# Splitting two feed-forwards' and narrow attention's weights one stage earlier

### What is the reference?

```python
# layer 0: 16 heads of 64
x = attn(ln(x, g1, b1), ln(x, g1, b1), Wq1, Wk1, Wv1, Wo1, bo1) + x
x = attn(ln(x, g2, b2), context, Wq2, Wk2, Wv2, Wo2, bo2) + x
h = ln(x, g3, b3) @ Wp + bp                  # 256 -> 2048
a, gate = split(h, 2)
x = a * gelu(gate) @ Wf + bf + x             # 1024 -> 256
# layer 1: 16 heads of 16
q, k, v = x @ Wq + bq, context @ Wk + bk, context @ Wv + bv
out = softmax(q k^T / 4) v @ Wo + bo
out = out + gelu(ln(out, ln_g, ln_b) @ W1 + b1) @ W2 + b2
x = x + out
```

### What does the change do?

- **Wp in two halves.** Two tiles `shared_w` (hi, lo) hold the first half of the value and of the gate columns of Wp. They are B's `wq` tiles, and are filled in B's last group, when the queries are all made: four ACT copies at steps m = 0 to 3 of its first batch (t = 12), four DVE subtractions at steps 6 to 9 of the group. The other half (`wp_rest`) is split in C's first group, at j = 0 and 1. Wf is still split at C's start.
- **Narrow attention's start in C.** A new class `NarrowStart`: POOL zeroes the slots at C's start; in C's last group PE transposes context 0 at j = 1, ACT and DVE split it at j = 2, Wk at j = 3, Wq at j = 3, 4 and 6, Wv at j = 6 and 7. SP loads context 1 once context 0 is turned. The normalisation of the last group moves from j = 2 to j = 1.
- **Value biases.** POOL's six copies move behind the first keys and queries; PE waits for them only at the values of the first two batches.
- **E's weights in D.** W1 is split into `shared_w` and W2's hi half is made in D's last group: ACT at t = 13 (W1) and t = 14 (W2), POOL's W1 subtractions at t = 15. Only W2's lo half is left at E's start.

The diff, cut:

```diff
+class NarrowStart:
...
+    def pool_zeros(self, pool):
+        for w in (self.wqh, self.wql):
+            self.nc.gpsimd.memset(f32(w[:, :, :].rearrange("p t n -> p (t n)")), 0.0).then_inc(self.zeroed, 1)
+        pool.wait_ge(self.zeroed, 2)
+        for w in (self.wkl, self.wvl):
+            self.nc.gpsimd.memset(f32(w[0:CR, 1, :]), 0.0).then_inc(self.zeroed, 1)
+        pool.wait_ge(self.zeroed, 4)
+
+    def sp_second(self, sp, c):
+        sp.wait_ge(self.turned, 1)
+        load_context(sp, self.k.ctx_raw, c, 1, self.second_in)
...
+    def act_step(self, act, j, banks):
+        nc, T = self.nc, self.T
+        if j == 2:
+            act.wait_ge(self.turned, 1)
+            nc.scalar.activation(T[:, 0, 0, :], banks[0][:, 0:SP], ACT.Copy).then_inc(self.c_hi, 1)
+            nc.scalar.activation(T[CR:128, 0, 2, :], banks[1][CR:128, 0:SP], ACT.Copy).then_inc(self.c_hi, 1)
+        if j == 3:
+            act.wait_ge(self.k.w_in["L1_xattn_Wk"], CONTEXT_LOADS)
+            nc.scalar.activation(self.wkh[:, :, :], self.raw["k"], ACT.Copy).then_inc(self.w_hi, 1)
+            act.wait_ge(self.k.w_in["L1_xattn_Wq"], 16)
+            act.wait_ge(self.zeroed, 4)
+        if j in (3, 6):
+            for s in range(2):
+                nc.scalar.activation(self.slots(self.wqh, j // 6, s), self.raw_slots(j // 6, s), ACT.Copy).then_inc(self.w_hi, 1)
+        if j == 6:
+            act.wait_ge(self.k.w_in["L1_xattn_Wv"], CONTEXT_LOADS)
+            nc.scalar.activation(self.wvh[:, :, :], self.raw["v"], ACT.Copy).then_inc(self.w_hi, 1)
...
@@ cross_attention, ACT @@
+                        if last and b == 0:
+                            to, at = next_columns(m)
+                            if m == 0:
+                                act.wait_ge(k.w_in["L0_xattn_Wp"], 16)
+                                act.wait_ge(q_mm, 2 * MT * NG)
+                            nc.scalar.activation(wqh[:, :, to], wp_raw[:, :, at], ACT.Copy).then_inc(wp_hi, 1)
@@ cross_attention, DVE, behind pt_evac(i) @@
+                        if last and 6 <= i % (GB * MT) < 10:
+                            n = i % (GB * MT) - 6
+                            to, at = next_columns(n)
+                            dve.wait_ge(wp_hi, n + 1)
+                            nc.vector.tensor_tensor(wql[:, :, to], wp_raw[:, :, at], f32(wqh[:, :, to]), ALU.subtract
+                                                    ).then_inc(wp_lo, 1)
@@ feed_forward, ACT @@
-            act.wait_ge(k.w_in[wp_name], 16)
-            for i, c in enumerate(parts):
-                nc.scalar.activation(wph[:, :, c], wp_raw[:, :, c], ACT.Copy).then_inc(w_hi, 1)
-            act.wait_ge(k.w_in[wf_name], 16)
-            nc.scalar.activation(wfh[:, :, :], wf_raw, ACT.Copy).then_inc(wf_hi, 1)
+            if gated:
+                act.wait_ge(k.w_in[wf_name], 16)
+                nc.scalar.activation(wfh[:, :, :], wf_raw, ACT.Copy).then_inc(wf_hi, 1)
...
+                    if g == 0 and j < 2 and gated:
+                        rest_weights(j)
+                    if gated and g == NG - 1:
+                        start.act_step(act, j, TB)
@@ feed_forward, DVE, behind hidden(g, j + 1) @@
+                    if g == 0 and j < 2 and gated:
+                        rest_weights(j)
                     if j == 0 and g:
                         x_update(g - 1)
-                    if g == NG - 1 and gated and j == 2:
+                    if gated and g == NG - 1:
+                        start.dve_step(dve, j, TB)
+                    if g == NG - 1 and gated and j == 1:
@@ feed_forward, PE @@
-            pe.wait_ge(w_lo, len(parts) // 2)
             product(0, 0)
...
+                    if j == 1 and gated and g == NG - 1:
+                        pe.wait_ge(x_done, 2 * g)
+                        start.pe_turn(pe, TB)
                     if j == HT // 2 - 1 and turns_tokens(g):
+                        if gated and g == NG - 1:
+                            pe.wait_ge(start.c_lo, 2)
@@ narrow_attention, POOL @@
-            pool.wait_ge(bv_in, 16)
-            for odd in range(2):
+
+            def value_biases(odd):
+                pool.wait_ge(bv_in, 16)
                 for s in range(NS):
                     nc.gpsimd.tensor_copy(v[:, odd, s, :, 1, :], bv[:, :, :]).then_inc(bv_set, 1)
...
                 queries_split(0, 0, 0, m)
+            value_biases(0)
+            value_biases(1)
...
+                        if g == NG - 1 and b == 3:
+                            c = slice(256 * m, 256 * (m + 1))
+                            pool.wait_ge(w1_hi, m + 1)
+                            nc.gpsimd.tensor_tensor(w1l[:, :, c], w1_raw[:, :, c], f32(w1h[:, :, c]), ALU.subtract
+                                                    ).then_inc(w1_lo, 1)
@@ narrow_attention, ACT, behind a step's exponentials @@
+                        if g == NG - 1 and b == 1:
+                            if m == 0:
+                                act.wait_ge(k.w_in["L1_xattn_W1"], 16)
+                            c = slice(256 * m, 256 * (m + 1))
+                            nc.scalar.activation(w1h[:, :, c], w1_raw[:, :, c], ACT.Copy).then_inc(w1_hi, 1)
+                        if g == NG - 1 and b == 2:
+                            if m == 0:
+                                act.wait_ge(k.w_in["L1_xattn_W2"], 16)
+                            c = slice(2 * m, 2 * m + 2)
+                            nc.scalar.activation(w2h[:, c, :], w2_raw[:, c, :], ACT.Copy).then_inc(w2_hi, 1)
@@ narrow_attention, PE @@
-            pe.wait_ge(w_lo, 1)
-            pe.wait_ge(c_lo, 2)
             keys(0, 0)
-            pe.wait_ge(ln.lo_done, KT)
-            pe.wait_ge(w_lo, 6)
             new_values(0, 0, OB[0:ST, 0:D])
...
-            pe.wait_ge(bv_set, 2 * NS)
...
                             pe.wait_ge(v_out, 2 * (t + 1))
+                            if t < 2:
+                                pe.wait_ge(bv_set, NS * (t + 1))
```

More of the change, by code:

```diff
@@ L1257, in _, with feed_forward @@
             project(1)
-def feed_forward(nc, k, a, nxt, p, gated, load_out, wp_raw, wf_raw, wp_name, wf_name, cols, src, gain, shift):
+def feed_forward(nc, k, a, nxt, p, gated, load_out, wp_raw, wf_raw, wp_name, wf_name, cols, src, gain, shift, first, out_hi=None, start=None):
     with ExitStack() as ctx:
@@ L1286, in feed_forward, with hidden_weights, rest_columns @@
         yT_done, y_turned, x_done = sem("yT_done"), sem("y_turned"), sem("x_done")
[L1287 to L1292, removed]
+        HALF = FF // 2
+        def hidden_weights(j, gate):
+            if not gated:
+                return first[0], first[1], 128 * j
+            hi, lo = first if j < HT // 2 else (rest_hi, rest_lo)
+            return hi, lo, 128 * (j % (HT // 2)) + HALF * gate
+        def rest_columns(half):
+            return slice(HALF * half, HALF * (half + 1)), slice(FF * half + HALF, FF * (half + 1))
         def turns_tokens(g):
@@ L1301, in _ @@
         def _(sp):
-            sp.wait_ge(w_hi, len(parts))
-            sp.wait_ge(w_lo, len(parts))
-            sp.wait_ge(wf_hi, 1)
+            if gated:
+                sp.wait_ge(w_hi, 2)
+                sp.wait_ge(w_lo, 2)
+                sp.wait_ge(wf_hi, 1)
             sp.wait_ge(wf_lo, 1)
@@ L1308, in _ @@
             if gated:
+                start.sp_second(sp, a["ctx_768"])
+                sp.wait_ge(start.w_lo, 6)
                 sp.wait_ge(ln.lo_done, (NG + 1) * KT)
@@ L1321, in _ @@
             ln.first_is_split(pool)
+            if gated:
+                start.pool_zeros(pool)
             for g in range(1, NG):
@@ L1379, in _, with rest_weights @@
             ln.first_is_ready(dve)
-            for i, c in enumerate(parts):
-                dve.wait_ge(w_hi, i + 1)
-                nc.vector.tensor_tensor(wpl[:, :, c], wp_raw[:, :, c], f32(wph[:, :, c]), ALU.subtract).then_inc(w_lo, 1)
-            dve.wait_ge(wf_hi, 1)
+            if gated:
+                dve.wait_ge(wf_hi, 1)
             nc.vector.tensor_tensor(wfl[:, :, :], wf_raw, f32(wfh[:, :, :]), ALU.subtract).then_inc(wf_lo, 1)
+            def rest_weights(half):
+                to, at = rest_columns(half)
+                dve.wait_ge(w_hi, half + 1)
+                nc.vector.tensor_tensor(rest_lo[:, :, to], wp_raw[:, :, at], f32(rest_hi[:, :, to]), ALU.subtract
+                                        ).then_inc(w_lo, 1)
             def hidden(g, j):
@@ L1444, in product @@
                 n = g * HT + j
-                for bank, at, used, done in ((AB, 128 * j, h_done, a_mm), (GBK, NW - FF + 128 * j, gelu_done, g_mm)):
+                for bank, gate, used, done in ((AB, 0, h_done, a_mm), (GBK, 1, gelu_done, g_mm)):
                     if done is a_mm and not gated:
@@ L1479, in _ @@
                 for j in range(HT):
-                    if g == 0 and j == HT // 2 - 1:
-                        pe.wait_ge(w_lo, len(parts))
+                    if g == 0 and j == HT // 2 - 1 and gated:
```

(5 more changed lines are left out.)

153 lines of the change are left out of this document (90 added, 63 removed).

### What did one profiled run look like?

How to read it: one execution, slowest core, us unless ns; L and a number is a source line. 1 busy time by engine, 2 the same in 40 slices (tenths; PEclk the granted TensorE clock), 3 DMA queues, 4 the chain that set the end, 5 groups by cost and what they waited for, 6 DMA issues and landing times. The chain is left out here.

```text
span 1491.8 us, 30487 instructions
## 1 busy us (share of the span) xinstructions
PE 1394.7 (93%) x12018; PEld 1181.3 (79%) x12018; DVE 930.8 (62%) x1745; ACT 867.9 (58%) x2421; POOL 361.5 (24%) x532
## 2 busy tenths in 40 slices
PE   6999999989999999999999998997899999998797
PEld 5787878767888888888888877997777777776687
DVE  3647473767766876777678764544566666676442
ACT  3646373756555565666566654443677767776454
POOL 1010010131211221112112200001565756564000
PEclk9999999999999999999999998998999999999899
DMA  9000000012000000000000002000100000000000
GB/s 253 13 1 1 1 2 1 2 32 98 9 9 9 9 9 9 9 11 14 2 14 11 2 1 86 1 0 13 30 18 9 17 17 18 17 10 2 1 25 25
DMA packets 25068, 30.27 MB, mean 20 GB/s; under 512 B 1408, under 2 KB 22880, under 8 KB 24672
## 3 DMA queue, kind: packets, MB, share of 16 engines
q1 hardware_dynamic: 24928, 28.33, 6.6%
HBM read 26.49 MB, written 1.84 MB: 19 GB/s over the span
## 5 line engine op out<-in xcount | busy, mean ns | idle before, releaser
L866 ACT ACTIVATE B_probs<-banks,B_neg_max 112x375 f32<-112x375 f32 x256 | 143.3, 573 | 110.6 <-DVE B_neg_max L986 110.6
L1802 DVE TENSOR_REDUCE D_neg_max<-banks 112x2 f32<-112x750 f32 x128 | 114.1, 934 | 84.4 <-PE banks L1936 84.4
L1706 ACT ACTIVATE D_probs<-banks,D_neg_max 112x375 f32<-112x375 f32 x256 | 143.2, 574 | 39.3 <-DVE D_neg_max L1802 39.3
L802 POOL TENSOR_TENSOR B_q_hi<-B_q_group,ones 128x224 fp32r<-128x224 f32 x64 | 38.0, 594 | 403.1 <-PE banks L1104 351.1
L986 DVE TENSOR_REDUCE B_neg_max<-banks 112x2 f32<-112x750 f32 x128 | 114.1, 933 | 25.1 <-PE banks L1104 23.7
L659 PE MATMUL banks<-B_ctxT,B_wk_hi 128*128 128x378 f32 x384 | 114.8, 353 | 3.8 <-DVE B_ctxT L711 2.2
L994 DVE TENSOR_SCALAR B_probs<-B_probs,B_rsums 112x375 f32<-112x375 f32 x256 | 104.5, 450 | 4.5
L1943 PE MATMUL banks<-ident,D_probs 112*126 112x112 f32 x768 | 97.0, 262 | 10.0 <-DVE D_probsT L1807 6.4
L659 PE MATMUL banks<-B_wv_hi,B_ctxT 128*126 128x512 f32 x288 | 105.9, 422 | 0.0
L1003 DVE TENSOR_TENSOR B_k_lo<-banks,B_k_hi 128x378 fp32r<-128x378 f32 x128 | 69.8, 548 | 53.4 <-ACT B_k_hi L880 53.4
L1127 PE MATMUL banks<-ident,B_probs 112*126 112x112 f32 x768 | 95.6, 260 | 6.6 <-DVE B_probs L994 5.3
(11 more groups left out here) (299 smaller groups left out, 3823.2 us busy)
## 6 DMA issues: line engine op xcount, KB each, us to landing
ctx<-in_ctx_dram SPq DMA_DIRECT2D x32, 189.0 KB
ctx<-in_ctx_dram SPq DMA_DIRECT2D x32, 92.2 KB
w_stage<-in_L_xattn_Wq_dram SPq DMA_DIRECT2D x2, 1024.0 KB, 8.1
w_stage<-in_L_xattn_Wp_dram SPq DMA_DIRECT2D x1, 2048.0 KB, 8.0
w_stage<-in_L_xattn_W_dram SPq DMA_DIRECT2D x2, 1024.0 KB, 6.3
out_dram<-x_tokens SPq DMA_DIRECT2D x4, 448.0 KB, 3.2
x_tokens<-in_x_dram SPq DMA_DIRECT2D x1, 1344.0 KB, 18.7
w_stage<-in_L_xattn_Wk_dram SPq DMA_DIRECT2D x1, 1024.0 KB, 9.5
```

Of the source, the lines that this page charges most:

```text
L866: nc.scalar.activation(P[:, c, 0:S], SB[0:N, c, 0:S], ACT.Exp, bias=nm[:, c:c + 1], accum_out=sm[:, c:c + 1]).then_inc(exp_done, 1)
L1706: nc.scalar.activation(P[:, m % 2, j, 0:S], SB[0:N, j, 0:S], ACT.Exp, bias=nm[:, m % 2, j:j + 1], accum_out=sm[:, odd, 4 * m + j:4 * m + j ...
L1802: nc.vector.tensor_reduce(nm[:, m % 2, 2 * half:2 * half + 2], SB[0:N, 2 * half:2 * half + 2, 0:S], AX.X, ALU.max, negate=True).then_inc(m ...
```

### What were the times without the change?

| | us |
|---|---|
| median of the runs (lowest) | 1498.04 (1495.55) |
| profiled execution: time | 1493.63 |
| profiled execution: span of the core | 1491.8 |
| PE busy / DVE / ACT / POOL | 1394.7 / 930.8 / 867.9 / 361.5 |
| mean granted clock of TensorE | 0.985 of full |

### What was predicted before the run?

TensorE was taken as the bound, with time to gain at stage borders. Gains 11.78 less losses 5.57 gave net 6.2, with the clock's 3.0 9.2 us: from 1495.7 to 1486.5, range 1478 to 1496.

### What happened to the run time?

Change in run time: -0.53%.

The changed kernel takes 1487.87 us (median of six executions, 1487.28 to 1489.53) beside 1495.53 for the kernel before in the same set. The ratio is 0.9947, 95% interval 0.9935 to 0.9958, so 6.3 to 9.7 us less. One of the six executions of the kernel before took 2686.52 us; the ratio leaves it out, and it is one of the three whose median stands as 1498.04 in "Time and profile before". The predicted time was 1486.5, in a range of 1478 to 1496. The profiled execution took 1487.69 (before 1493.63), its span is 1485.5 (1491.8), TensorE's mean granted clock 0.988 (0.985).

The account below looks back on a forecast made before the run.

Parts of the forecast that it names:

- Start of C, gain 3.67: Border into gated feed-forward: PE's first product at 903.4, 0.4 after the addition, not at 907.07; 3.67 us gained.
- Wf's split at C's start, "free": Start of gated feed-forward: first output needs Wf only after two rounds of products, later than its split; no cost.
- Rest of the gated weights, loss 1.45: C's first blocks: copies and subtractions queued behind hidden stall PE 0.9, then 0.55; loss 1.45 us (0 to 4.4).
- Clock at C, 2.2 of which two thirds: Start of gated feed-forward: low clock costs some 2.2 us; shorter pause was to recover two thirds.
- Last group of C, loss 0.95: C's last group: six context transposes on PE cost 0.65 us, pieces at j = 6 before the last rounding 0.3.
- Start of D, gain 5.31: Border into narrow attention: context 0 and weights are ready, keys(0,0) start at 1038.53, not 1043.84; 5.31 us gained.
- Value biases, loss 1.67: Narrow attention: POOL's copies, 2.49 us, before context 1's split, with 0.82 to spare; loss 1.67 us (0 to 2.49).
- Start of E, gain 2.80: Border into last feed-forward: PE starts at 1391.99, not 1394.53, and first output needn't wait; 2.80 us gained in all.
- the clock's part: Start of last feed-forward: low clock costs some 2.4 us; a pause 1.7 long was to recover two thirds.
- Copies, loss 0.5 in B and 1.0 in D: Weight copies inside cross and narrow attention, mostly hidden: losses 0.5 us (0 to 5.2) and 1.0 (0 to 5.0).
- the slower rival: Last groups of B and D: copies lengthen loops by their own length, price 10.2 us, time 1498.2; chance 0.06.
- POOL's zeroing beside DVE's Wf subtraction: C's start: by the shared-interface rule DVE's 2.29 us would become 4.6, still ahead of first output; sum unchanged.

Follow-up runs that it names:

- e7: Changed kernel with value biases at narrow attention's start, rest of the gated weights in four pieces and Wf in two: 1483.39 us, ratio 0.9923 to the kernel before.
- e1: Changed kernel with POOL's six value-bias copies back at narrow attention's start, before the first split of keys: 1484.19 us, ratio 0.9922 to the kernel before.
- e2: Changed kernel with only Wf's first two hidden blocks split at C's start, the other six at j = 0, rest of Wp at j = 1 and 2: 1488.14 us.
- e3: Changed kernel with the rest of the gated weights split in four half-size pieces, at j = 0 to 3 of C's first group: 1484.67 us, ratio 0.9925.
- e6: Changed kernel with 20 added products on PE, results unread, in two waits at the end of narrow attention: 1485.06 us, ratio 0.9928 to the kernel before.
- e8: Changed kernel with early value biases, gated weights' rest in four pieces, Wf in two, and added unread products at three borders: 1475.99 us, ratio 0.9877.
- e5: Changed kernel with added unread products in PE's waits at the ends of cross attention, gated feed-forward and narrow attention: 1482.03 us, ratio 0.9904.
- e9: Same as e8, but PE waits for Wo's DMA only at narrow attention's first projection, not before its first scores: 1476.23 us, ratio 0.9883.
- e4: Changed kernel with the last feed-forward's part undone, W1 and W2 split at its start as in the kernel before: 1491.20 us, ratio 0.9958.

### Why the prediction came out as it did

The time was 1.4 us from the predicted one, and most steps had the right place. The nearness is in part luck: in the traces the gains are 2.1 us smaller than in the sum (12.7 against 14.8) and the losses 1.1 smaller (4.5 against 5.6), so the errors offset each other. The value that the change was set against was near, too: the middle of 1493.63 and 1498.04 is 1495.8, not 1495.7, and the kernel before took 1495.53.

- **Start of C, gain 3.67: 3.39.** The 0.4 behind the addition was taken from D's first instruction. PE starts 0.69 to 0.84 behind it at all three borders in the changed kernel. ACT's first row already said so: 903.57, 0.59 behind the addition.
- **Wf's split at C's start, "free": wrong at full clock.** The step placed the first output behind two rounds of products and didn't follow ACT's queue: Wf 1.92, table load 1.28, GELU. With the clock up, PE waits 1.05 where the slow products of before hid the same work but for 0.30.
- **Rest of the gated weights, loss 1.45: 1.02,** at the third output instead of the first two. Together the two queues cost 2.07 - 0.30 = 1.77.
- **Clock at C, 2.2 of which two thirds: all of it came,** and the queues ate it. C8 went from 34.20 to 33.92, a net 0.28; with the waits of 1.77 added, the clock gave 2.05. e7's 32.70 shows that the waits were the price. That all of it came is chance of this execution: of the seven profiles with this border and no added products, four (e1, e2, e3, e6) were low for 3.3 or 3.4 us here, and with the changed kernel's code (e1, e6) C8 is then 34.5 to 34.8, longer than before the change. With products added in B's tail it was at full clock in three of three.
- **Last group of C, loss 0.95: 0.5.** From C's ninth GELU to its last addition 96.87 became 97.38. The six transposes alone had 0.65 in the sum; a loss at j = 6 doesn't show.
- **Start of D, gain 5.31: 4.52** up to the first maximum behind the addition (0.39 + 18.47 became 0.85 + 13.49), 0.46 of the difference being the later start. The keys came 4.86 earlier; the other 0.3 was lost behind them, where PE was low for 6.0 us against 4.7.
- **Value biases, loss 1.67: 1.2** (D4 15.20 against 13.96 with 3.4 us of low clock, 14.19 against 12.98 without). Mechanism and place as predicted, the spare read as 0.82 was a little more.
- **Start of E, gain 2.80: 2.26 + 0.45.** The sum is close to the forecast, but the clock's part failed: 2.4 of which two thirds were to come, and E's start stayed low for 3.7 us. The premise was the length of the one wait in front of E (4.20 to 1.66). In the changed kernel's profile the clock fell at 1385.6, before that wait began (1388.71 - 1.95 = 1386.76) and behind waits inside D's tail (1.04, 0.82, 0.57 and 1.87 us): e6 filled the 1.87 and part of the wait in front of E, and the low stretch went. Full clock is worth 23.66 - 22.53 = 1.1 in E8, not 2.4, since GELU's chain takes its part back: in e6 PE waits 0.87 for E_hidden_lo at the first output, 0.27 in the changed kernel.
- **Copies, loss 0.5 in B and 1.0 in D: 0.69 and 0.3.** So ACT's wait covers nearly all of its copies in D; the slower rival, with copies that cost their own length, is out.
- **Not in the sum:** B's tail, low for 10 us before and after, 3.5 us that no step touched.
- **POOL's zeroing beside DVE's Wf subtraction**: the subtraction took 2.29 as before. The two overlapped for 0.75 us only, and a memset reads no tile, so the Trainium skill's rule (GPSIMD Engine Reference, section 8) was hardly put to it.

The sum as measured: 3.39 + 0.28 + 4.52 + 2.71 - 0.5 - 1.2 - 0.69 - 0.3 = 8.2 us, against 7.7 by the medians and 9.2 as predicted. The two profiles are only 6.3 apart, because the changed kernel's was also low at 310 (1.8 us) and in D4 (1.0), and D's tail was 0.9 shorter.

What stays open: what lowers the clock in D's first steps (in eleven of the twelve profiles tabled above it is low for a while between the first keys and the seventh maximum, e8 among them), how much of D's full clock in e5, e8 and e9 the added products cause, how large e1's and e3's gains are beyond what their traces show, and why PE's first product comes 0.69 to 0.84 behind an addition where a transposition came after 0.39.

### What carries over to other kernels?

When weights are prepared one stage earlier, follow each engine's queue at the new stage's start with PE at full clock: work that slow products had hidden comes into the path as soon as the clock is up. Split what must stand in such a queue into pieces as short as the wait that they stand in, and put set-up work where its engine waits anyway, as POOL does at narrow attention's start. Look at the granted clock in the tail of a stage, not only behind the border: there, products that nobody reads (e5) took 6.4 us off the changed kernel by the ratios, the shorter pieces and the early biases (e7) 3.6.

### What did the runs show of the hardware?

- PE fell to 0.50 in B's tail in nine profiles of nine, among waits of 1.44, 0.91 and 1.04 us: behind the first of them, and at the latest within the third. 32 added products of 128x256 kept it at 1.00 and the projection's products 0.12 apart instead of 0.21, in three profiles of three.
- The same instructions get different clocks in different executions: the stretch around D's start was at the low level for 10.2 us in the changed kernel, 6.8 in e2 and e4 and 0 in e3, whose instructions there are the same, and 0 or 3.4 us at 310 in two executions of the kernel before. One profile of each kernel is not enough to compare stretches of a few us.
- PE's first product of a stage starts 0.69 to 0.84 us after the last addition in front of it where it waits for no weights; the transposition that stood there before started 0.39 after.
